# Order of the copies, of the softmax and of the first pair of tokens' expert work in a three-stage decoder layer

## The diff under test

Self-attention: the banks of P11 and P12 are exchanged, and so are those of X0 and X1; ScalarE copies P00 to P03 in one run and K2 and K3 behind them; at the start the splits of the V weights stand between the Q copies; GpSimd's second low split of the O weights stands behind the first normalisations; in duo 0 TensorE makes K3 behind P01. Passes (duo 0, p 0), (duo 7, p 0) and (duo 7, p 1) take each row sum right behind the next bank's subtraction, and duo 7's output rows are added behind the sums. Window: the first copy of tile 0's values stands ahead of the split of the rows of tile 1. Expert: banks H, G, L and D are turned by two; the wait for the latent weights' copies stands ahead of H2 of duo 0 in place of ahead of H0; VectorE does the layer norm of duo 1 between duo 0's squares, and the low splits of the down weights between the last squares.

```diff
...
 Window = namedtuple("Window", "sync gpsimd scalar vector tensor")
 WindowSync = namedtuple("WindowSync", "load_first load_x load_key rest")
 WindowPool = namedtuple("WindowPool", "constants add_norm spread_keys rest")
-WindowAct = namedtuple("WindowAct", "scale_biases weights_high rows_high k_out q_out rest")
+WindowAct = namedtuple("WindowAct", "scale_biases weights_high rows_high k_out q_out v_out rest")
 WindowVector = namedtuple("WindowVector", "groups layernorm apply_norm clear_pads softmax_of rest")
 Expert = namedtuple("Expert", "sync gpsimd scalar vector tensor")
 ExpertSync = namedtuple("ExpertSync", "load_rows load_constants rest")
...
     score = psum[0:4]
 
     BANK = {"Y1": 0, "V0": 1, "K0": 2, "K1": 3, "P00": 2, "K2": 0, "P01": 3, "P02": 2, "P03": 1, "K3": 3, "O0": 2,
-            "Q0": 0, "Y0": 3, "V1": 1, "Q1": 2, "Q2": 0, "P10": 2, "P11": 3, "P12": 0, "P13": 2, "Q3": 1, "O1": 3,
-            "X0": 1, "X1": 2}
+            "Q0": 0, "Y0": 3, "V1": 1, "Q1": 2, "Q2": 0, "P10": 2, "P11": 0, "P12": 3, "P13": 2, "Q3": 1, "O1": 3,
+            "X0": 2, "X1": 1}
     AHEAD = {"X0": 2, "X1": 2, "Y1": -1}
     AHEAD.update({f"{n}{c}": 1 for n in "KQ" for c in range(4)})
     work = Banks(nc, sems, "a_work", psum[4:8], BANK, AHEAD, DUOS - 1)
...
         rstd_of(0)
         rstd_of(1)
         bias_residual(0, 0)
-        for h in range(2):
-            split_low("o", h)
+        split_low("o", 0)
 
         for d in range(DUOS):
             if d > 0:
                 bias_residual(d, 0)
             for r in range(4):
                 normalise(d, 0, r)
+            if d == 0:
+                split_low("o", 1)
             if d + 2 < DUOS:
                 rstd_of(d + 2)
             if d == DUOS - 2:
...
         act.wait_ge(bias_scaled, 3)
         for c in range(4):
             k_out(0, c)
-        for h in range(2):
-            split_weight("v", h)
         for c in range(4):
             q_out(0, c)
+            if c < 2:
+                split_weight("v", c)
         for p in range(2):
             x_hi(1, p)
         for h in range(2):
...
             if more:
                 for c in range(2):
                     k_out(d + 1, c)
-            for r in range(2):
+            for r in range(4):
                 probT_out(d, 0, r)
             if more:
-                k_out(d + 1, 2)
-            for r in range(2, 4):
-                probT_out(d, 0, r)
-            if more:
-                k_out(d + 1, 3)
+                for c in range(2, 4):
+                    k_out(d + 1, c)
             o_hi(d, 0)
             if more:
                 q_out(d + 1, 0)
...
             if d == DUOS - 2:
                 window.scale_biases()
         window.weights_high()
+        window.v_out(0, 0)
         window.rows_high(1)
 
     def vector(dve, window):
...
         dve.wait_ge(rows_loaded, 32)
         dve.wait_ge(zeros_ready, 1)
 
-        def last_softmax(p, done):
-            for r in range(4):
+        def last_softmax(p):
+            less_max(DUOS - 1, p, 0)
+            for r in range(1, 4):
                 less_max(DUOS - 1, p, r)
-            row_sum(DUOS - 1, p, 0)
-            y_out(done, 1 - p)
+                row_sum(DUOS - 1, p, r - 1)
+            row_sum(DUOS - 1, p, 3)
+
+        def first_softmax():
+            less_max(0, 0, 0)
             for r in range(1, 4):
-                row_sum(DUOS - 1, p, r)
+                less_max(0, 0, r)
+                row_sum(0, 0, r - 1)
+            row_sum(0, 0, 3)
 
         def softmax(m, p, done):
             for r in range(3):
                 less_max(m, p, r)
             row_sum(m, p, 0)
-            if done >= 0:
-                y_out(done, 1 - p)
+            y_out(done, 1 - p)
             less_max(m, p, 3)
             for r in range(1, 4):
                 row_sum(m, p, r)
 
         for d in range(DUOS):
             more, two = d < DUOS - 1, d + 2 < DUOS
-            if more:
+            if d == 0:
+                first_softmax()
+            elif more:
                 softmax(d, 0, d - 1)
             else:
-                last_softmax(0, d - 1)
+                last_softmax(0)
             values_out(d, 0)
+            if not more:
+                y_out(d - 1, 1)
             if two:
                 layernorm(d + 2)
             else:
...
             if more:
                 softmax(d, 1, d)
             else:
-                last_softmax(1, d)
+                last_softmax(1)
+                y_out(d, 0)
             values_out(d, 1)
             if d == DUOS - 2:
                 window.apply_norm(0)
...
             prob_transposes(d, 0, 0)
             if more:
                 transposed(d + 1, "K", 2)
+
+            last_key = 1 if d == 0 else 3
             for r in range(1, 4):
                 prob_transposes(d, 0, r)
-            if more:
-                transposed(d + 1, "K", 3)
+                if more and r == last_key:
+                    transposed(d + 1, "K", 3)
             attend(d, 0)
             scores(d, 1)
             if more:
...
                 k_out(i + 1)
             for r in range(2, 4):
                 exp(i, 0, r)
-            v_out(i, 0)
+            if not isinstance(i, int) or i > 0:
+                v_out(i, 0)
             if isinstance(i, int) and i in (3, LAST - 1, LAST):
                 early.up_high(act, (3, LAST - 1, LAST).index(i) + (i > 3))
             if real(i - 1):
...
             for c in range(1, KC):
                 early.lat_high(act, c)
 
-        return WindowAct(scale_biases, weights_high, rows_high, k_out, q_out, rest)
+        return WindowAct(scale_biases, weights_high, rows_high, k_out, q_out, v_out, rest)
 
     def vector(dve, expert):
         def layernorm(m):
...
     zveps, zrstd = sb("zveps", [P, 2]), sb("zrstd", [P, 2])
     yo = sb("yo", [P, 2, DIM])
 
-    bank_of = {f"H{c}": c % 4 for c in range(IC)}
-    bank_of.update({"X0": 5, "X1": 6, "G": 0, "R0": 4, "L": 1, "R1": 7, "D0": 2, "D1": 3})
+
+    bank_of = {f"H{c}": (c + 2) % 4 for c in range(IC)}
+    bank_of.update({"X0": 5, "X1": 6, "G": 2, "R0": 4, "L": 3, "R1": 7, "D0": 0, "D1": 1})
     work = Banks(nc, ctx, "c_work", psum, bank_of, {"X0": 1, "X1": 1}, DUOS - 1)
 
     const_step = sem("const_step")
...
             behind = not isinstance(d, int) or d > 0
             for c in range(IC):
                 square(d, c)
+                if c == 0 and not behind:
+                    layernorm(1)
+                if c == 1 and not behind:
+                    apply_norm(1)
+                if c > IC - DPARTS and not behind:
+                    split_low(c - IC + DPARTS - 1)
                 if c == 0 and behind:
                     z_scale(d - 1, 1)
                 if c in (1, 3) and behind:
                     y_out(d - 1, c // 2)
-            if isinstance(d, int) and d == 0:
-                for n in range(DPARTS):
-                    split_low(n)
+            if not behind:
+                split_low(DPARTS - 1)
             gate_top(d)
             if not isinstance(d, int) or d < DUOS - 1:
                 for p in range(2):
...
             sum_out(d, 1)
 
         def rest():
-            layernorm(1)
-            apply_norm(1)
             steps(dve, slot, DUOS - 3, DUOS - 1, first_full=2)
             z_scale(DUOS - 1, 1)
             y_out(DUOS - 1, 1)
...
 
             u = f"H{c}"
             work.wait_free(pe, u, m)
+            if isinstance(m, int) and m == 0 and c == 2:
+                pe.wait_ge(early.lat_out, KC)
             if c == 0:
                 for p in range(2):
                     work.wait_read(pe, f"X{p}", m)
...
 
         def rest(window_read_out):
 
-            pe.wait_ge(early.lat_out, KC)
             window_read_out()
             pe.wait_ge(early.up_lo, KC)
             steps(pe, slot, DUOS - 2, DUOS - 1)
```

## The program it belongs to

```python
# x, ctx: (32, 64, 512) float32
x = x + self_attention(layernorm(x))        # 32 heads of 16, causal softmax over 64 keys, q/k/v/o projections with biases
x = x + window_attention(layernorm(x), ctx) # per sequence: channels 64, time 512; 8 heads, 16 keys around each place
x = x + expert(layernorm(x))

def expert(h):
    logits = h @ gate_w                     # 8 experts
    w2 = top_k(logits, 2)[0].sum(-1)
    shared = relu(h @ up_w) ** 2 @ down_w   # 512 -> 1024 -> 512
    routed = ((h @ fc1 @ expert_w) * w2) @ fc2
    return layernorm(shared + routed, gamma, beta)
```

## The kernel as it stood

| what | value |
|---|---|
| median of 3 runs | 797.34 us (794.46 to 798.14) |
| the profiled execution: time, span | 793.48 us, 791.6 us |
| TensorE products busy | 755.2 us, 95% of the span |
| VectorE, ScalarE, GpSimd busy | 523.6, 442.9, 330.6 us |
| granted TensorE clock, mean | 0.996 |
| chain of waits that ended last | 84% TensorE, 6% ScalarE, 5% VectorE, 3% issue |
| TensorE busy in 0 to 20, 20 to 40, 40 to 60 us | 17.31, 16.52, 20.00 us |
| TensorE busy in 130 to 250 us | 117.94 of 120 us |
| TensorE busy in 250 to 270, 270 to 290, 290 to 310 us | 18.68, 15.94, 16.50 us |
| TensorE busy in 540 to 560, 560 to 580 us | 18.71, 19.18 us |
| TensorE's wait for a Q copy at 20.38 us | 0.49 us |
| TensorE's wait for `c_hidden` at 550.53 us | 0.60 us |

### Profiler output for the unedited kernel

The page is one execution under the profiler, slowest core; times in us unless marked ns, Lnnn a source line. Parts: engine busy times, 40 slices in busy tenths (PEclk is TensorE's granted clock), DMA queues, the critical chain, the costliest instruction groups (busy, mean ns, idle before and its releaser), DMA issues.

```text
span 791.6 us, 30743 instructions
## 1 busy us (share of the span) xinstructions
PE 755.2 (95%) x12993; PEld 648.4 (82%) x12993; DVE 523.6 (66%) x1103; ACT 442.9 (56%) x933; POOL 330.6 (42%) x388
## 2 busy tenths in 40 slices
PE   8899998999999887999999999999999999999996
PEld 8788887888888666888888788776798898898895
DVE  5778886777887786777787778653645355355343
ACT  6645454554545447999988998875432332332320
POOL 3523343432344343565445445514552352352341
PEclk9999999999999999999999999999999999999999
DMA  7110102023110111262232324215021021120110
GB/s 283 63 56 29 59 24 82 2 82 121 33 55 28 42 49 62 73 238 75 89 110 66 112 86 146 87 50 181 21 80 46 34 79 39 40 79 3 50 54 27
DMA packets 31600, 58.15 MB, mean 73 GB/s; under 512 B 3889, under 2 KB 4273, under 8 KB 31537
## 3 DMA queue, kind: packets, MB, share of 16 engines
q1 hardware_dynamic: 31536, 57.25, 21.5%
HBM read 44.65 MB, written 12.58 MB: 72 GB/s over the span
## 4 chain that ended last, share of the span: by engine, by line
PE 84%; ACT 6%; DVE 5%; issue 3%; DMA 1%; POOL 1%; POOLq 0%; ACTq 0%; DVEq 0%
PE bank L119 49%; PE bank L1269 7%; PE bank L1291 5%; PE bank L1256 4%; PE bank L1222 3%; PE bank L634 3%; PE bank L648 2%; PE bank L623 2%; PE bank L1307 2%; ACT a_stage L360 1%; PE bank L1249 1%; PE bank L1301 1%; ACT a_kT L342 1%; DVE a_stage L472 1%; DVE a_mx L470 1%
## 5 line engine op out<-in xcount | busy, mean ns | idle before, releaser
L294 POOL TENSOR_TENSOR a_stage<-a_stage,a_rs 128x512 f32<-128x512 f32 x64 | 65.5, 1046 | 107.7 <-DVE a_rs L480 107.7
L1606 ACT ACTIVATE c_relu<-bank 128x256 f32<-128x256 f32 x64 | 24.6, 384 | 107.7 <-PE bank L119 107.7
L353 ACT ACTIVATE a_stage<-a_stage 128x512 f32<-128x512 f32 x64 | 40.3, 631 | 66.1 <-DVE a_stage L472 65.6
L1103 DVE TENSOR_REDUCE b_mx<-bank 128x8 f32<-128x384 f32 x128 | 67.8, 550 | 12.2 <-PE bank L1256 12.2
L1027 ACT ACTIVATE b_probT<-bank 128x512 f32<-128x512 f32 x128 | 66.6, 605 | 13.3 <-PE bank L1269 13.2
L119 PE MATMUL bank<-e_xT_hi,e_up_hi 128*128 128x256 f32 x256 | 72.6, 284 | 1.3 <-ACT e_lat_f L1432 0.7
L119 PE MATMUL bank<-e_xT_hi,e_up_lo 128*128 128x256 f32 x256 | 72.5, 283 | 0.0
L119 PE MATMUL bank<-e_xT_lo,e_up_hi 128*128 128x256 f32 x256 | 72.4, 283 | 0.0
L948 POOL TENSOR_TENSOR b_kmask<-b_k_flat,b_place_of 128x1024 f32<-128x1024 f32 x32 | 60.0, 1895 | 25.6 <-PE bank L1256 25.6
L1107 DVE TENSOR_TENSOR b_prob<-bank,b_mx 128x384 f32<-128x384 f32 x128 | 67.4, 548 | 0.0
L1559 POOL TENSOR_TENSOR c_hid_lo<-c_hidden,c_hid_hi 128x256 fp32r<-128x256 f32 x64 | 49.3, 776 | 40.8 <-ACT c_hid_hi L1610 40.8
(11 more groups left out here) (214 smaller groups left out, 2152.9 us busy)
## 6 DMA issues: line engine op xcount, KB each, us to landing
a_xin<-in_x SPq DMA_DIRECT2D x8, 512.0 KB, 4.1
a_xres<-in_x SPq DMA_DIRECT2D x16, 256.0 KB, 3.4
after_attention<-a_yo SPq DMA_DIRECT2D x16, 256.0 KB, 2.2
b_xin<-after_attention SPq DMA_DIRECT2D x16, 256.0 KB, 2.8
b_xres<-after_attention SPq DMA_DIRECT2D x16, 256.0 KB, 2.8
b_cin<-in_ctx SPq DMA_DIRECT2D x16, 256.0 KB, 2.6
b_cin_v<-in_ctx SPq DMA_DIRECT2D x16, 256.0 KB, 2.6
after_window<-b_yo SPq DMA_DIRECT2D x16, 256.0 KB, 2.4
```

Source lines behind the costliest of these rows:

```text
L294: pool.tensor_tensor(prob[:, r], prob[:, r], rs[:, r].unsqueeze(2).to_broadcast([P, GH, SEQ]), ALU.mult).then_inc(prob_ready, 1)
L353: act.activation(prob[:, r], prob[:, r], ACT.Exp).then_inc(exp_done, 1)
L1103: dve.tensor_reduce(mx[:, r, :], scores_of(r), AX_X, ALU.max).then_inc(mx_ready, 1)
```

## Timing with the edit

The edit saved 0.72% of the run time.

The changed kernel took 789.96 us (median of 4 runs, 789.28 to 791.58) beside 797.55 us for the kernel before (4 runs, 794.46 to 798.14): ratio 0.9928, 95% interval 0.9900 to 0.9955. The same kernel was timed once more among the experiments: 793.06 us (12 runs, 790.23 to 794.92) beside 795.73 us, ratio 0.9958, interval 0.9939 to 0.9978. The ratios make the gain 5.7 us in the first and 3.3 us in the second.

A forecast was written before the change was run, and what follows sets the result against it. TensorE, busy in 95% of the span, was taken as the bound. Terms -1.1 + 0.6 + 0 - 1.2 - 1.3 - 2.1 made about -5 us; half a microsecond allowed back gave 797.3 - 4.5 = 792.8 us, range 789.0 to 797.0.

The forecast's parts named there:

- Start: Start of self-attention: with the V weight splits spread, waits of 0.7 us before the transposes and 0.5 us of the table go, -1.1 us.
- Pass 0: Duo 0, pass 0: last subtraction one row sum later, K copies later, K3 waits for P01's copy; 0.6 us lost.
- Steady loop: Seven duos: 0.3 us waits before the attention product mostly go, P11 loses about 0.25 us to Q2's copy; net 0.
- Duo 7: Duo 7: GpSimd's normalisations end earlier, part of 3.3 us before the transposes goes, window's first scores wait; net gain 1.2 us.
- Early copy of the values: Window: copying the values early removes the 1.3 us wait before the window's transposes, -1.3 us.
- Expert stage: Expert stage: waits of 0.7 and 0.8 us and the 0.6 us of the table go, -2.1 us together.

## Looking back

### Why the prediction held, and which of its steps did not

The forecast was 792.8 us within 789 to 797, from a start, a pass 0, a steady loop, a duo 7, an early copy of the values and an expert stage. The changed kernel took 789.96 us in the first runs and 793.06 us in later ones, against 797.55 and 795.73 us for the kernel before (ratios 0.9928 and 0.9958). The sum held by luck in part, because two errors of opposite sign stood in it.

The main cause of the measured gain is that waits of TensorE went at three places: at the start of the expert stage (2.8 us in the traces), at the window's first values, copied earlier (about 1.5 us), and at the start, where the Q copies come earlier (0.9 us). Of these the expert stage's change was measured by itself: a ratio of 0.9961 (interval 0.9930 to 0.9992), which is 3.1 us. The earlier copies at the start were measured with the steady loop's (0.9964, interval 0.9937 to 0.9991), and the early copy of the values was never run alone: its share is read from the traces.

The new softmax orders in duo 0 and duo 7, together with K3's early place (the fourth K product for the next duo, made two transposes earlier in duo 0), cost time. The forecast took them as a small net gain (0.6 us lost, 1.2 us won). With these alone put back the kernel took 788.46 us (ratio to the kernel before 0.9904, interval 0.9875 to 0.9933) where the changed kernel took 793.06 us on the same chip (0.9958, interval 0.9939 to 0.9978). So they cost about 4.6 us, while the rest of the change gave 7.6 us (5.3 to 9.9 by its interval), where the forecast had 4.5 for the same parts. Of these 3.1 us more, 0.7 is in the expert stage and 0.2 in the early copy; the rest is not assigned.

- **Start, forecast -1.1 us.** Right, with 0.9 us measured. With the copies alone changed, the prob transposes of pass 0 started at 33.72 us in place of 34.66.
- **Pass 0, forecast +0.6 us.** This step failed. The order of events was the one foreseen (the fourth subtraction comes a row sum later, the K copies behind it, K3 waits for P01's copy), but its size was wrong. Duo 0's first attention product started at 42.45 us, where it starts at 38.54 us with the rest of the change and the old order. Of these 3.9 us, 1.6 us is a fall of the granted clock to 0.50 behind the stall of 2.9 us for K0's bank. K3's place makes 1.4 us (its wait of 0.69 us, and 0.78 us for the last copies) and the later subtraction 0.9 us; these two come from one profile of a kernel that had the old order and K3 early, after its own clock is taken out, and K3's place was never put back by itself. The forecast left out the clock and the second wait that K3's place brings. Part of the clock is chance: behind the old stall of 2.1 us it fell too, in three profiles of five.
- **Steady loop, forecast 0.** Right in both halves: the waits of 0.3 us before the attention products went, and P11's wait of 0.22 us for Q2's copy came, in each of seven duos. From duo 0's first attention product to duo 1's it is 33.1 us in the kernel before as in the one with the copies alone changed.
- **Duo 7, forecast -1.2 us.** This step failed in its sum. The idle time before the transposes shrank (3.8 to 2.2 us) and the window's scores waited for the fourth subtraction (1.7 us), both as foreseen, and with the missing clock taken out the stretch from P11 of duo 6 to duo 7's last attention product was 1.1 us shorter (32.6 us in place of 33.7). But the clock fell in this duo in all three profiles with the new order and in none of five with the old one, at 1.6 to 1.7 us each. As measured the stretch took 34.2 to 34.3 us with the new order and 33.7 us with the old: half a microsecond lost. The forecast added up waits and left out what they do to the clock.
- **Early copy of the values, forecast -1.3 us.** Right, and about 1.5 us in the traces: from duo 7's last attention product to the window's second scores it is 17.1 to 17.4 us in the three profiles without it and 15.5 to 15.9 us in the five with it. A new wait of 1.3 us for `b_kmask`, which GpSimd makes, came in its place and yet cost nearly nothing. The window's first product with its values starts 1.5 us earlier (11.09 us behind duo 7's last attention product in place of 12.61), and an instruction fetch starts 2.4 us behind that product in both kernels. TensorE waits for this fetch at the second scores, for 1.8 to 1.9 us before and for 0.6 to 0.9 us now: the wait for `b_kmask` runs beside the fetch. The forecast had neither of these two waits, so that the gain came through whole was luck.
- **Expert stage, forecast -2.1 us.** Mechanism right, size too small: from the last prob transposes to the end it is 260.8 to 260.9 us in all six profiles with the change and 263.7 us in both without, 2.8 to 2.9 us less. The forecast added the three waits as the timeline prints them (0.69, 0.60 and 0.82 us). A printed idle time begins at the modelled end of the last matmul, while the next could have been issued before that end: ahead of the down projection the starts of two neighbouring matmuls stand 1.21 us apart (563.76 to 564.97) where they stand 0.24 us apart without the wait (561.28 to 561.52). That wait was worth about 1.0 us and not 0.8.

The first measurement (5.7 us) and the second (3.3 us) have overlapping intervals and may be one and the same gain. Their two profiles differ mainly in one event: the first lacks a wait for no engine of 1.9 us near 129 us and the fall of the clock behind it. In seven profiles of eight, all but this first one, a fetch of instructions lay at the end of a burst of data transfers and ended 1.2 to 1.5 us before TensorE went on (at 128.27 for 129.70 in the second profile); in the first profile it had ended at 123.85, ahead of the burst. No run moved a fetch, so the cause of this wait is inferred from the times.

### What to carry to other kernels

When a bound engine's idle time is rearranged, look at the granted clock behind each wait and not only at the sum of the waits: in this kernel 1.1 us saved in duo 7 was paid back with 1.65 us of half clock. Where a wait is put down to no engine, look in the DMA records for an instruction fetch that ended shortly before. Time a change of some microseconds with its parts put back one after another on the same chip; here leaving a part out more than doubled the gain (a ratio of 0.9904 in place of 0.9958), while putting back only pass 0's softmax (0.9959) or only duo 7's (0.9964) gave no gain that the runs resolve. And compare marks inside the traces, stage by stage: the expert stage's 2.8 us shows to 0.1 us in every trace, while the spans of the same kernel differ by 2.7 us.

### What the runs showed of the hardware

- The granted clock of TensorE has two levels in these profiles, 1.00 and 0.50; a value between is a microsecond that holds both. The Trainium skill (TensorE: Matmul & The Clock Gate, section "What's actually happening") says that the gate goes by how busy the engine has lately been and knows only these two; the two levels in the windows agree, and every fall in the eight profiles stands behind idle time. Every fall but one cost 1.5 to 1.7 us; the one in the kernel with pass 0's softmax put back, which met a second wait, cost 3.1 us.
- The length of a wait does not decide alone whether the fall comes. Behind the stall of 2.1 us in pass 0 the clock fell in three profiles of five, behind that of 2.9 us in three of three. Near 128 us it fell behind four waits of 1.83 to 1.91 us and not behind those of 2.33, 2.06 and 1.39 us. One execution had between one and six falls (1.7 us of clock missing in the profile before, 11.5 us in that of pass 0 put back); of 26 falls in the eight profiles 17 stood behind waits for no engine, which the change did not aim at. This is part of why the runs of one kernel differ: of 31 runs of the kernel before on one chip, the fastest (790.66 us) had a mean granted clock of 0.996 and the two slowest (799.67 and 799.83 us) 0.985 and 0.988.
- TensorE's waits for no engine look like waits for instructions. Of those of 0.5 us or more, 45 in eight profiles end 1.1 to 1.6 us after a 16 KB fetch on the instruction queue, and two do not. They are not constant: the one near 128 us was 2.33, 2.06, 1.88, 1.91, 1.83, 1.89 and 1.39 us in seven profiles, with the fetch at the end of a burst of data transfers, and absent in the eighth, with the fetch ahead of the burst.
